# Eight more experts' second products as three fp32r products, in the first feed-forward layer

## The edit

Eight experts of FFN0 (the second sequence's 13, 15, ..., 27, items 45 to 59) get the three-product form too. The list of split items is kept per layer, the weights' high and low parts are made about twelve to sixteen items earlier (items 34 to 43 in place of 46 to 59), and in FFN0 the remainder of the gated tile is computed by GpSimd; in FFN1 it stays with VectorE. The two ring buffers of four tiles are shared.

```diff
--- before.py
+++ after.py
@@ -119,9 +119,9 @@
 
 SPLIT_OUT = tuple(range(3, 28, 2))
 OUT_PIECES = [(a, min(a + PIECE // P, len(SPLIT_OUT))) for a in range(0, len(SPLIT_OUT), PIECE // P)]
-OUT_HIGH_AFTER = dict(zip((46, 50, 54, 58), OUT_PIECES))
-OUT_LOW_AFTER = dict(zip((47, 51, 55, 59), OUT_PIECES))
-SPLIT_OUT_FROM = (19, 7)
+OUT_HIGH_AFTER = dict(zip((34, 37, 40, 42), OUT_PIECES))
+OUT_LOW_AFTER = dict(zip((35, 38, 41, 43), OUT_PIECES))
+SPLIT_OUT_FROM = {FFN0: (EXPERTS, 13), FFN1: (19, 7)}
 OUT_RING, OUT_HIGH_LAG, OUT_LOW_LAG = 4, 3, 4
 
 HIGH_ORDER = FIRST_WEIGHTS + SMALL_WEIGHTS + REW1 + RETAINING
@@ -456,8 +456,9 @@
         gb_acc, hg_out = signal("gb_acc", sum(ROWS_FROM) - CB), signal("hg_out", CB * EXPERTS)
         ex_out = signal("ex_out", ALL_ITEMS - CB)
         s_out_high, s_out_low = sem("s_out_high"), sem("s_out_low")
-        out_items = [e for e in range(ALL_ITEMS) if e % ITEMS in SPLIT_OUT and e % ITEMS >= SPLIT_OUT_FROM[e // ITEMS]]
-        gh_out, gl_out = Signal(sem("gh_out"), [0, 0, len(out_items)]), Signal(sem("gl_out"), [0, 0, len(out_items)])
+        out_items = {layer: [e for e in range(ALL_ITEMS) if e % ITEMS in SPLIT_OUT and e % ITEMS >= first[e // ITEMS]]
+                     for layer, first in SPLIT_OUT_FROM.items()}
+        gh_out, gl_out = (Signal(sem(n), [len(out_items[FFN0]), 0, len(out_items[FFN1])]) for n in ("gh_out", "gl_out"))
         y_acc, y_out, yt_acc = signal("y_acc", CB), signal("y_out", CB), signal("yt_acc", CB)
 
         def qk_read(layer, u):
@@ -560,7 +561,7 @@
 
         def by_split(layer, e):
 
-            return layer == FFN1 and e in out_items
+            return e in out_items[layer]
 
         def second_weights(a, b):
 
@@ -711,6 +712,13 @@
                 n, a, b = piece
                 pool.wait_ge(s_hi, hi_at(piece))
                 pool.tensor_tensor(LO[n][:, a:b], raw_of(piece), HI[n][:, a:b].bitcast(F32), ALU.subtract).then_inc(s_lo_pool, 1)
+
+            def gated_low(layer, e):
+
+                n = out_items[layer].index(e)
+                pool.wait_ge(gh_out.sem, gh_out.at(layer, n + 1))
+                pool.tensor_tensor(gL[n % OUT_RING], hsb[e % NH], gH[n % OUT_RING].bitcast(F32),
+                                   ALU.subtract).then_inc(gl_out.sem, 1)
 
             def out_low_weights(a, b):
 
@@ -813,6 +821,8 @@
                         residual(layer, 1, RESIDUAL_AFTER[e])
                     if layer == FFN0 and e in RET_LOW_AFTER:
                         low_weights(RET_LOW_AFTER[e])
+                    if layer == FFN0 and by_split(layer, e - OUT_LOW_LAG):
+                        gated_low(layer, e - OUT_LOW_LAG)
                     if layer == FFN0 and e in OUT_LOW_AFTER:
                         out_low_weights(*OUT_LOW_AFTER[e])
                     if layer == FFN0 and e == NEXT_VAR + 1:
@@ -1011,10 +1021,10 @@
 
             def gated_high(layer, e):
 
-                n = out_items.index(e)
+                n = out_items[layer].index(e)
                 act.wait_ge(hg_out.sem, hg_out.at(layer, routed(e) + 1))
                 if n >= OUT_RING:
-                    act.wait_ge(ex_out.sem, ex_out.at(layer, ex_n(out_items[n - OUT_RING])))
+                    act.wait_ge(ex_out.sem, ex_out.at(layer, ex_n(out_items[layer][n - OUT_RING])))
                 act.activation(gH[n % OUT_RING], hsb[e % NH], ACT.Copy).then_inc(gh_out.sem, 1)
 
             def gates_exact(layer, g):
@@ -1434,9 +1444,9 @@
                         last.then_inc(ex_out.sem, 1)
                     return
                 if by_split(layer, e):
-                    j = out_items.index(e)
+                    j = out_items[layer].index(e)
                     at = SPLIT_OUT.index(k) * P
-                    if e == out_items[0]:
+                    if layer == FFN0 and e == out_items[layer][0]:
                         pe.wait_ge(s_out_low, len(OUT_PIECES))
                     pe.wait_ge(gl_out.sem, gl_out.at(layer, j + 1))
                     for i, (w, y) in enumerate(((out_high, gH), (out_low, gH), (out_high, gL))):
@@ -1945,7 +1955,7 @@
                 for e in range(ALL_ITEMS):
                     if e % ITEMS:
                         gated_by(layer, e)
-                    if by_split(layer, e - OUT_LOW_LAG):
+                    if layer == FFN1 and by_split(layer, e - OUT_LOW_LAG):
                         gated_low(layer, e - OUT_LOW_LAG)
                     if layer == FFN0 and e in SPLIT_AFTER:
                         low_weights(REW1[SPLIT_AFTER[e]])
```

## The program it belongs to

```python
# x: (16, 256, 128); each of the 8 cores has two sequences of 256 tokens
x = x + 0.5 * ffn(layernorm(x))
x = x + retention(layernorm(x))
x = x + 0.5 * ffn(layernorm(x))

def ffn(x):
    xn = rmsnorm(x, gamma1)
    attn_out = attention(xn) @ o_w + o_b + xn          # 16 heads of 64, rotary, causal
    an = rmsnorm(attn_out, gamma2)
    shared = gelu(an @ sh_w1 + sh_b1) @ sh_w2 + sh_b2
    gates = top3_of(softmax(an @ router_w + router_b)) # 31 experts, zero for all but three
    h = gelu(einsum('bsd,edh->besh', an, re_w1) + re_b1)
    routed = einsum('bse,besh,ehd->bsd', gates, h, re_w2) + einsum('bse,ed->bsd', gates, re_b2)
    return shared + routed + an + attn_out
```

## Where the time went without the edit

| | before |
|---|---|
| median of 3 runs | 318.67 us |
| profiled execution | 318.19 us, span 316.4 us on its slowest core |
| cores | 315.5 to 316.4 us, granted clock 1.000 (one core 0.995) |
| TensorE (PE) busy | 305.2 us, 96% |
| VectorE (DVE) busy | 236.2 us, 75% |
| ScalarE (ACT) busy | 227.1 us, 72% |
| GpSimd (POOL) busy | 161.3 us, 51% |
| chain that ended last, by engine | PE 84%; ACT 5%; DVE 3%; DMA 2%; issue 2%; POOL 2% |
| L1447 PE, second products of experts in fp32 | 34.1 us + 26.7 us, x114 and x94 matmuls (two for each product) |
| L1001 ACT, GELU of a 128x256 tile | 475 to 476 ns each |

### Its profile

How to read it: one execution, slowest core, us unless ns; L and a number is a source line. 1 busy time by engine, 2 the same in 40 slices (tenths; PEclk the granted TensorE clock), 3 DMA queues, 4 the chain that set the end, 5 groups by cost and what they waited for, 6 DMA issues and landing times.

```text
span 316.4 us, 6983 instructions; the slowest of 8 cores (315.5 to 316.4 us)
## 1 busy us (share of the span) xinstructions
PE 305.2 (96%) x2300; PEld 259.7 (82%) x2300; DVE 236.2 (75%) x750; ACT 227.1 (72%) x635; POOL 161.3 (51%) x256
## 2 busy tenths in 40 slices
PE   8699999999999999999999979999999999999996
PEld 8557777787799999997889968777778679999995
DVE  2798788875469958869689589978994735794773
ACT  3688778959896767636467856678885997586782
POOL 2256987986334544524149364787998633140000
PEclk9999999999999999999999999999999999999999
DMA  6893755363559089300011001112210002808930
GB/s 132 204 251 109 190 155 137 109 168 83 120 72 269 34 189 292 89 0 0 2 66 69 2 0 67 67 69 80 88 70 33 2 2 58 310 8 153 270 95 17
DMA packets 20226, 32.68 MB, mean 103 GB/s; under 512 B 3296, under 2 KB 6368, under 8 KB 20064
## 3 DMA queue, kind: packets, MB, share of 16 engines
q1 hardware_dynamic: 20192, 32.26, 37.8%
HBM read 24.25 MB, written 0.39 MB: 78 GB/s over the span
## 4 chain that ended last, share of the span: by engine, by line
PE 84%; ACT 5%; DVE 3%; DMA 2%; issue 2%; POOL 2%; SPq 1%; DVEq 0%; ACTq 0%
PE bank L1163 11%; PE scores L1163 10%; PE transposes L1447 8%; PE scores L1228 8%; PE transposes L1163 7%; PE bank L1447 7%; PE transposes L1246 6%; PE bank L1196 5%; PE bank L1259 5%; DMA G<-in_wv 2%; PE scores L1579 2%; PE bank L1260 2%; PE scores L1232 2%; ACT G L920 2%; PE bank L1443 1%
## 5 line engine op out<-in xcount | busy, mean ns | idle before, releaser
L920 ACT ACTIVATE G<-scores,negm 128x128 f32<-128x128 f32 (+1 forms) x128 | 52.2, 422 | 17.1 <-DVE negm L1842 8.7
L787 POOL TENSOR_SCALAR G<-G,rinv 128x128 f32<-128x128 f32 (+1 forms) x128 | 52.8, 432 | 13.1 <-DVE rinv L1850 13.0
L1001 ACT ACTIVATE V<-scores,c_cols 128x256 f32<-128x256 f32 x86 | 40.0, 475 | 15.1 <-PE scores L1163 14.8
L1163 PE MATMUL scores<-actH,hi_rew 128*128 128x256 f32 x84 | 35.7, 425 | 0.0
L742 POOL TENSOR_TENSOR E<-E 128x512 f32<-128x512 f32 x25 | 31.9, 1277 | 7.1 <-DMA E<-E 5.0
L1931 DVE TENSOR_TENSOR V<-V,C 128x256 f32<-128x256 f32 x68 | 32.7, 509 | 3.5 <-ACT V L1001 3.0
L1447 PE MATMUL transposes<-V,c_rew 128*128 128x256 f32 x114 | 34.1, 380 | 0.0
L1228 PE MATMUL scores<-E 64*128 64x128 f32 (+1 forms) x256 | 29.6, 350 | 0.3 <-DVE E L1760 0.3
L907 ACT ACTIVATE PT<-transposes 128x768 f32<-128x768 f32 x32 | 26.2, 819 | 3.4 <-PE transposes L1246 3.4
L1001 ACT ACTIVATE V<-transposes,c_cols 128x256 f32<-128x256 f32 x42 | 20.0, 476 | 10.4 <-PE transposes L1163 10.2
L1246 PE MATMUL transposes<-c_identf,G 128*128 128x128 f32 x192 | 26.5, 274 | 0.7 <-ACT PT L907 0.4
(11 more groups left out here) (339 smaller groups left out, 900.5 us busy)
## 6 DMA issues: line engine op xcount, KB each, us to landing
C<-gates SPq DMA_DIRECT2D x34, 256.0 KB, 9.1
E<-E SPq DMA_DIRECT2D x50, 128.0 KB, 2.1
PT<-gates SPq DMA_DIRECT2D x18, 256.0 KB, 6.8
staged<-in_rew SPq DMA_DIRECT2D x7, 256.0 KB, 7.8
c_rew<-in_rew SPq DMA_DIRECT2D x7, 256.0 KB, 4.2
c_decay<-in_decay SPq DMA_DIRECT2D x1, 1024.0 KB, 6.4
G<-G SPq DMA_DIRECT2D x8, 128.0 KB, 2.0
G<-in_wv SPq DMA_DIRECT2D x2, 256.0 KB, 6.8
```

The costliest lines, as they stand in the source:

```text
L787: last = pool.tensor_scalar(w, w, rinv[:, n % NPB, q, h:h + 1], 1.0, ALU.mult, ALU.mult)
L920: last = act.activation(prob[:, u % NPB, h, a:b], S[u % 2][:, h, a:b], ACT.Exp, bias=negm[:, u % 2, q, h:h + 1], scale=-1.0 if layer == FF ...
L1001: act.activation(hsb[e % NH], h_ps(e), ACT.Gelu, bias=col("shb1") if k == 0 else col("reb1", k - 1)).then_inc(h_out.sem, 1)
L1163: last = pe.matmul(dst, w if tok is None else y, y if tok is None else w, start=k == 0, stop=k == 2)
```

## Forecast, written ahead of the run

TensorE was taken to bound the kernel in the second half of the first feed-forward layer; eight split experts give 0.6 us, less a few tenths for late tiles, so 318.2 us, range 317.4 to 319.3.

## Measured

Run time stayed within half a per cent, up by 0.37%.

| | before | changed |
|---|---|---|
| median | 318.60 us (10 runs) | 319.64 us (10 runs, 319.18 to 319.97) |
| ratio, 95% interval | | 1.0037 [1.0025, 1.0049] |
| profiled execution | 318.19 us, span 316.4 us | 319.97 us, span 318.1 us |
| PE busy | 305.2 us | 304.5 us |
| DVE, POOL busy | 236.2, 161.3 us | 240.8, 168.3 us |

The kernel became 0.37% slower by the ratio of the table; the two medians lie 1.0 us (0.33%) apart. TensorE is busy 0.7 us less; the span is longer all the same.

What follows compares the result with a forecast made beforehand.

Steps and rivals of the forecast that it cites:

- TensorE bounds the stretch: Second half of the first feed-forward layer: TensorE is busy without a gap and carries the chain that ended last.
- A split item gives back 0.07 to 0.08 us, eight give 0.6: On TensorE, a split expert beside a plain one takes 1.49 us against 1.56 for two plain; eight give 0.6 us.
- The weights' earlier place costs nothing on the path: Splitting the weights moves to earlier items, where ScalarE and GpSimd have idle time; claimed cost on the path: nothing.
- The chain for the last split item (gate, round, subtract): Four items before the end: copy and subtraction end near 138.7 us, just in time, perhaps 0.5 us late with VectorE's delay.
- The strongest way to the other side: Extra GpSimd work holds VectorE back 1.5 to 2 us, TensorE waits: 319.7 us; chance of over 0.3% slower 0.10.
- Beside a GpSimd addition a gating product takes 0.69 us: VectorE slowed by GpSimd: four gating products took 2.77 us, 0.69 each, against under 0.4 undisturbed.

## Review

### Why the prediction was wrong

The prediction said 318.2 us, within 0.3% of before; the changed kernel took 319.64, 1.0 us more (a ratio of 1.0037), above the range's end of 319.3.

The main cause is the order of GpSimd's instructions. The remainder of the gated tile of item 55 was written behind the addition for the retention's second rotated pair. That addition waits for a product on VectorE that ended at about 135.6 us. ScalarE had the rounded tile ready at 134.2; GpSimd stood idle for 1.34 us, then added for 1.39 us, then computed the remainder, and TensorE, which could have begun item 55 at 137.0, began at 138.12. This cost 1.1 us, on all eight cores, and more than ate the gain of 0.3. With only that addition moved from item 58 to item 63, behind the remainders, and the work of all engines unchanged, the ratio to the kernel before was 1.0001 [0.9991, 1.0011], against 1.0037 [1.0025, 1.0049] for the changed kernel: the whole loss is gone.

The Trainium skill's page "PSUM — Partial Sum Buffer", section "Engine vs sequencer instructions", says that the queues of ScalarE, VectorE and GpSimd are strictly first in, first out. The trace agrees: GpSimd is idle for 1.34 us with a remainder's inputs ready.

Point by point:

- TensorE bounds the stretch: right for the kernel before. In the changed kernel the chain that ended last ran through VectorE and GpSimd until 138.1 us. Its PE share was 73% and 75% in two profiles, against 84% and 79% in two of the kernel before; with the order mended it was 78%, so the share alone proves little.
- A split item gives back 0.07 to 0.08 us, eight give 0.6: the price is right, the count is not. The price came from items that have a first product beside them. Five of the eight have one, and they gave 0.35 us together, 0.07 each (9.60 us down to 9.25 for the same items); 0.06 us of it was lost again just ahead of them. The three at the tail gave nothing: there the tail of nine items took 3.72 us once begun, and 3.69 with all plain. The real gain was half of the sum.
- The weights' earlier place costs nothing on the path: not quite. A second low part of GpSimd now runs beside VectorE's normalisation for retention, which took 2.54 us instead of 1.55, and TensorE waited up to 0.3 us for it. With this part of the change alone, six of eight cores of the profile were 0.5 us later over the stretch, but the time was 1.0004 [0.9996, 1.0013] of before, so it is a small term at most.
- The chain for the last split item (gate, round, subtract) is the one at risk, with its gated tile ready at about 137.4 us and its subtraction done near 138.7, just in time: this was the failed step. The gated tile was indeed there then (its rounding began at 137.43). But the step looked at the last split item and at durations only, took it that GpSimd subtracts as soon as the rounded tile is there, and did not lay the added steps into GpSimd's program among what stood there already. The first of the three tail items was held up, by a neighbour and not by its own chain: 1.1 us where the forecast had at most 0.5 us, and from another cause. With the addition behind the remainders the last item's own chain was just in time, as forecast, and cost 0.04 us at most.
- The strongest way to the other side was named as GpSimd's load slowing VectorE until TensorE waits, 319.7 us. The time was close to that by coincidence, the mechanism was not: with only the order mended the wait was gone, though VectorE was slowed by as much (its last eight gating products took 5.60 us, in the changed kernel 5.59). The slowing itself is real: before, these eight took 4.27 us. Four of them took 3.57 us beside GpSimd's work, 2.77 in the kernel before. The Trainium skill's page "GPSIMD Engine Reference", section "1. Specifications", names contention between GpSimd and VectorE operations with two SBUF inputs; the trace agrees with these two numbers. VectorE had the slack for it.
- Beside a GpSimd addition a gating product takes 0.69 us: that is the mean of four unlike ones. They took 0.41, 1.49, 0.67 and 0.41 us, and the 1.49 is the one beside most of the addition of 1.39.
- Giving the remainders to VectorE, as in the second layer, is no way out: 1.0032 [1.0020, 1.0043] of the time before, since VectorE then has no gap left and sets the pace.

What stays open: why the 0.2 to 0.3 us left in the trace after mending the order does not show in the time. The interval reaches down to 0.9991, which just holds it. The traces point to the normalisation: with the order mended, five cores went through the second half of the experts in 23.5 to 23.6 us and three, where it came late, in 23.8 to 24.0, against 23.8 before, and the time is that of the slowest core, which in the profile was one of these three (it had a late exchange in retention too). No run has the split items with the weights' parts left at their old place, so this is argued and not shown.

### What to carry to other kernels

When a step is added to an engine that has time to spare, write out that engine's program around it and ask what each step ahead of it waits for; a half-idle engine still delays by the wait of whatever stands at the head of its queue. A step whose result is needed late goes behind the ones that the bounding engine needs next. And price a replaced matmul in the neighbourhood in which it will stand: here the same swap gave 0.07 us between fp32r products and nothing among fp32 ones.

### What was not expected of the hardware

The exchanges in retention (a pair of transfers of 128 KB each) land after 1.9 to 2.1 us, but in every profile some cores (one to seven) have one that lands after 3.3 to 4.3 us, and then TensorE mostly waits, 0.2 to 0.9 us. On the changed kernel it is the third pair, issued around 167 us on the slowest core:

```profile
L484 SPq DMA_DIRECT2D G<-G x2: 465/532/598, 166.8 to 167.3; - x2
DMA to landing us min/median/max: 1.9/3.1/4.3
```

On that core a load of 16 KB of instructions begins at 169.2 us, while the exchange is still under way. In this profile six cores have a late landing; on the other five of them the load begins 1.0 to 1.2 us after the pair's second issue. On the two cores whose load begins at 165.3 or 170.3 us, before the pair or behind it, the pair landed after 2.1 us. In one profile of the kernel before no core waited, in the other two of eight did. That the instruction load is what delays the exchange is read from this coincidence on the eight cores of one profile and was not tried by itself.

VectorE and GpSimd slow each other. Of the two normalising instructions (128x128) the first took 1.30 us before, beside one GpSimd operation of 1.27, and the second 0.33, beside none; in the changed kernel each stood beside one, and both took 1.30. The other way, with the remainders on VectorE and VectorE without a gap, GpSimd's addition of 128x512, 1.39 us in the changed kernel, took 4.07 us on all eight cores:

```profile
138.69 4.07 POOL L753 TENSOR_TENSOR E<-E 128x512 f32<-128x512 f32 x1 [3.24 <-DVE E L1762]
```

Nothing waited for it there, as retention needs it late.
